# Moving the root product of a relational graph layer into its tile loop, with packed step words and contiguous step tables

### What does this kernel compute?

```python
def _rgcn_layer(x, src, dst, edge_type, w_rel, root, bias):
    seg = dst * NUM_REL + edge_type
    sums = segment_sum(x[src], seg, N * NUM_REL)
    cnt = segment_sum(ones, seg, N * NUM_REL)
    mean = (sums / maximum(cnt, 1.0)[:, None]).reshape(N, NUM_REL, -1)
    return einsum('nrd,rdo->no', mean, w_rel) + x @ root + bias

h = maximum(_layernorm(x), 0.0)
edge_type = argmax(edge_attr[:, 16:26], axis=1)
y = relu(_rgcn_layer(h, src, dst, edge_type, w_rel1, root1, b1))
x = x + _rgcn_layer(y, src, dst, edge_type, w_rel2, root2, b2)
x = x + attention(relu(_layernorm(x)), ...)     # GATv2, not touched by the change
```

### What does the change do?

The root product and the bias leave the prologue and `NextRows`. In both passes each tile now also loads its own 120 rows from the gather table (`own`), transposes them behind the ten relations' means, and multiplies them as an eleventh block of weights, followed by the bias row. The prologue loads x straight into `A`, where it stays as the residual; the first pass no longer touches `A`, its relu reads the product from PSUM. Step tables are laid out with consecutive steps along a partition, so their way to DRAM is contiguous, and the group number and the ring place share one word: the group in the low 10 bits, the place above them. The prologue makes its tables earlier and reads them back under the later stores.

```diff
@@ prologue, tables @@
-link(v.tensor_scalar(qtab[:, 0, :], gs[:, :], 1.0, None, ALU.add))
-link(v.tensor_scalar(qtab[:, 1, :], ring[:, 0, :], float(G * W), None, ALU.mult))
+link(v.tensor_scalar(ring[:, 0, :], ring[:, 0, :], float(G * W * QPACK), 1.0, ALU.mult, ALU.add))
+link(v.tensor_tensor(qtab[:, :], ring[:, 0, :], gs[:, :], ALU.add))
@@ prologue, tables to DRAM (and eight more like it) @@
-sp.dma_start(base_dram.rearrange("(c p) -> p c", p=P), tabf[:, :]).then_inc(s_step, 16)
+sp.dma_start(base_dram.rearrange("(p c) -> p c", p=P), tabf[:, :]).then_inc(s_step, 16)
@@ prologue, order of VectorE's extra work @@
-                            if b == 4:
-                                counted(1, gs, QCOLS, ALU.is_lt)
-                            if b == 5:
-                                counted(2, lw, WCOLS, ALU.is_le)
-                            if b == 6:
-                                counted(3, gt, SCOLS, ALU.is_lt)
-                            if b == 7:
-                                tables()
+                            if b == TABLES_AT - 1:
+                                counted(1, gs, snum, QCOLS, ALU.is_lt)
+                                counted(2, lw, snumw, WCOLS, ALU.is_le)
+                                counted(3, gt, snums, SCOLS, ALU.is_lt)
+                                tables()
+                                dve.wait_ge(s_src, 16)
+                                link(v.tensor_copy(srcc, raws[:, :]))
@@ prologue, ScalarE @@
-                        load_x(0)
...
-                        load_x(1)
+                        for b in range(NB):
+                            load_x(b)                # straight into A_all
...
-                            if 1 <= b <= NB:
-                                turned(2 * b - 2)
-                                turned(2 * b - 1)
-                            if b >= 2:
-                                out_rows(2 * b - 4)
-                                out_rows(2 * b - 3)
@@ prologue, TensorE @@
-                                t.matmul(to, ht[p % 2][:, q * TN:(q + 1) * TN], wt[:, :], start=True, stop=False)
-                                last = t.matmul(to, ones[0:1, 0:TN], brow[0:1, :], start=False, stop=True)
@@ both passes, SyncE @@
+                            if k == 0:
+                                sp.dma_start(own[odd][:, :], table[ds(n * TN, TN), 0:D]).then_inc(s_sr[odd], 16)
@@ both passes, VectorE @@
-                            at, width = part * 4 * TN, 4 * TN if part < 2 else 2 * TN
+                            at, width = part * 4 * TN, 4 * TN if part < 2 else 3 * TN
...
-                            if here and k == 4:
+                            if here and k == 4 and not first:
                                 dve.wait_ge(s_m, n + 1)
                                 to = A_all[0:TN, ds(n * D, D)]
                                 v.tensor_tensor(to, to, po, ALU.add).then_inc(s_add, 1)
@@ both passes, TensorE @@
+                                t.transpose(pT[2][:, 2 * TN:3 * TN], own[odd][:, :], ident[0:TN, 0:TN]).then_inc(s_t, 1)
...
-                                for r in range(NREL):
-                                    last = t.matmul(po, St[:, r * TN:(r + 1) * TN], wrel[:, r * D:(r + 1) * D], start=(r == 0), stop=(r == NREL - 1))
-                                last.then_inc(s_m, 1)
+                                for r in range(NREL + 1):
+                                    t.matmul(po, St[:, r * TN:(r + 1) * TN], wrel[:, r * D:(r + 1) * D], start=(r == 0), stop=False)
+                                t.matmul(po, ones[0:1, 0:TN], brow[0:1, :], start=False, stop=True).then_inc(s_m, 1)
...
-                groups = load(pe, PE_, qgroup, UN * i, UN, GROUPS)
-                rings = load(pe, PE_, qring, UN * i, UN, (QSLOTS - 1) * G * W)
+                packed = load(pe, PE_, qgroup, UN * i, UN, PTOP)
...
-                                    gp1, to = count(groups[k]), within(rings[k], (QSLOTS - 1) * G * W)
+                                    gp1, to = count(packed[k]), within(packed[k] >> 10, (QSLOTS - 1) * G * W)
@@ NextRows @@
-                    v.tensor_scalar(self.hn[odd][:, 0:D], A_all[0:TN, ds(n * D, D)], 0.0, None, ALU.max).then_inc(self.s_hn, 1)
-                if here and k == 9:
...
-                    v.tensor_copy(self.ht[:, :], self.ptr).then_inc(self.s_ht, 1)
...
-                    v.tensor_tensor(A_all[0:TN, ds(n * D, D)], self.po, self.xt[odd][:, :], ALU.add).then_inc(self.s_y, 1)
+                    nc.vector.tensor_scalar(self.hn[odd][:, 0:D], self.po, 0.0, None, ALU.max).then_inc(self.s_add, 1)
...
-                    t.transpose(self.ptr, self.hn[odd][:, 0:D], ident[0:TN, 0:TN]).then_inc(self.s_t, 1)
...
-                    t.matmul(self.po, self.ht[:, :], self.wt[:, :], start=True, stop=False)
-                    t.matmul(self.po, self.ones[0:1, 0:TN], self.brow[0:1, :], start=False, stop=True).then_inc(self.s_m, 1)
...
-                    sp.dma_start(self.xt[odd][0:rows, :], x[ds(n * TN, rows), :]).then_inc(self.s_x[odd], 16)
```

More of the change, by code:

```diff
@@ L76 @@
 QTOP = (QSTEPS - 1) * SLOT
+QPACK = 1024
+PTOP = (QSLOTS - 1) * G * W * QPACK + GROUPS
 XROWS = N - (QT - 1) * TN
@@ L79 @@
 NB = QT // BT
+HB = 4
+TABLES_AT = 4
 LOCALS = 16
@@ L93 @@
 assert E == TILES * P and TILES == GROUPS * G and GROUPS == ROUNDS * SLOTS and TILES == CH * CT
+assert GROUPS < QPACK and PTOP < 2 ** 24
 assert UN * READ_AT >= GROUPS - 1 + ALOOK and UN == ALOOK and QROUNDS == READ_AT + QT - 1 and QT == NB * BT
@@ L279, in prologue @@
                 tabf = sbuf(st, "tabf", [P, SCOLS])
-                qtab = sbuf(st, "qtab", [P, 2, QCOLS], I32)
+                qtab = sbuf(st, "qtab", [P, QCOLS], I32)
                 qtabf = sbuf(st, "qtabf", [P, QCOLS])
                 wtab = sbuf(st, "wtab", [P, WCOLS], I32)
[L283 to L290, removed]
+                hb = [sbuf(st, f"t1_h{k}", [TN, BT * W]) for k in range(HB)]
+                stat = [sbuf(st, f"t1_st{b}", [TN, BT, nc.vector.BN_STATS_DIM]) for b in range(NB)]
+                mv = [sbuf(st, f"t1_mv{b}", [TN, BT, 2]) for b in range(NB)]
+                rs = [sbuf(st, f"t1_rs{b}", [TN, 3, BT]) for b in range(NB)]
                 eps = sbuf(st, "t1_eps", [P, 1])
@@ L320, in _, with store @@
                         rels.fetch(sp, 0, 1)
-                        for b in range(NB):
+                        def store(b):
                             sp.wait_ge(s_hn, b + 1)
                             sp.dma_start(htab[0][b * BT * TN:(b + 1) * BT * TN, :].rearrange("(i p) w -> p i w", p=TN),
[L324 to L327, removed]
@@ L328, in _ @@
-                        sp.wait_ge(s_tab, 1)
[L329 to L333, removed]
-                            sp.dma_start(base_dram.rearrange("(c p) -> p c", p=P), tabf[:, :]).then_inc(s_step, 16)
[L335 to L338, removed]
+                                         hb[b % HB][:, :].rearrange("p (i w) -> p i w", w=W)).then_inc(s_out[b % HB], 16)
@@ new lines, in _ @@
+                        for b in range(TABLES_AT):
+                            store(b)
+                            if b == 0:
+                                sp.dma_start(raws[:, :].rearrange("p (c j) -> p c j", j=P), src.rearrange("(c p j) -> p c j", c=CT, p=CH)).then_inc(s_src, 16)
+                        sp.wait_ge(s_tab, 1)
+                        sp.dma_start(qstep_dram[0:QPLANE].rearrange("(p c) -> p c", p=P), qtab[:, :]).then_inc(s_step, 16)
+                        sp.dma_start(qstep_dram[QPLANE:].rearrange("(p c) -> p c", p=P), wtab[:, :]).then_inc(s_step, 16)
@@ new lines, in _ @@
+                        sp.dma_start(qbase_dram.rearrange("(p c) -> p c", p=P), qtabf[:, :]).then_inc(s_step, 16)
+                        sp.dma_start(base_dram.rearrange("(p c) -> p c", p=P), tabf[:, :]).then_inc(s_step, 16)
+                        sp.dma_start(attcol_dram.rearrange("(p c) -> p c", p=P), tab[:, 4, :]).then_inc(s_step, 16)
+                        for k in range(4):
+                            plane = step_dram[1].rearrange("s k -> (s k)")[k * PLANE:(k + 1) * PLANE]
+                            sp.dma_start(plane.rearrange("(p c) -> p c", p=P), tab[:, k, :]).then_inc(s_step, 16)
@@ L345, in _ @@
[L345 to L349, removed]
+                        for b in range(TABLES_AT, NB):
+                            store(b)
+                            if b in (6, 7):
+                                sp.wait_ge(rels.s_used, b - 5)
+                                rels.fetch(sp, 1, b - 6)
+                            if b == 8:
+                                sp.wait_ge(s_step, 176)
+                                for to, of in ((qgroup, qstep_dram[0:QPLANE]), (qlast, qstep_dram[QPLANE:]), (attcol, attcol_dram)):
+                                    sp.dma_start(to, of.rearrange("(a s) -> a s", a=1)).then_inc(s_step, 16)
```

(173 more changed lines are left out.)

129 lines of the change are left out of this document (36 added, 93 removed).

### Where does the old version spend its time?

The page is one execution under the profiler, slowest core; times in us unless marked ns, Lnnn a source line. Parts: engine busy times, 40 slices in busy tenths (PEclk is TensorE's granted clock), DMA queues, the critical chain, the costliest instruction groups (busy, mean ns, idle before and its releaser), DMA issues. The chain is left out here.

```text
span 16954.4 us, 280061 instructions
## 1 busy us (share of the span) xinstructions
PE 10332.8 (61%) x59599; PEld 9330.2 (55%) x59600; DVE 7921.4 (47%) x17429; ACT 2060.0 (12%) x5956; POOL 8999.8 (53%) x9486
## 2 busy tenths in 40 slices
PE   4555556666666555455666656665666666666666
PEld 3555556666666544445555555554555555555555
DVE  2444334444444433333454544554455555555556
ACT  1000000000000000000000000001333333333332
POOL 1555555555555454455555555554555555555555
PEclk6777777777777766667777777777777788778888
DMA  3444334334333322223433333334666666666666
GB/s 72 105 102 102 72 67 81 80 80 80 79 80 80 69 54 53 53 57 61 80 77 78 77 77 77 78 78 101 168 178 178 180 184 177 180 178 182 182 178 183
DMA packets 1435273, 1822.83 MB, mean 108 GB/s; under 512 B 381400, under 2 KB 1000240, under 8 KB 1428502
## 3 DMA queue, kind: packets, MB, share of 16 engines
q1 hardware_dynamic: 912640, 881.78, 20.7%
q0 software_dynamic: 300000, 634.20, 18.9%
q10 hardware_dynamic: 222113, 300.75, 5.8%
HBM read 1355.30 MB, written 458.67 MB: 107 GB/s over the span
## 5 line engine op out<-in xcount | busy, mean ns | idle before, releaser
L694 POOL DMA_INDIRECT p_g<-htab,p_i x6250 | 5919.4, 947 | 5247.5 <-ACT p_i L711 3470.6
L907 PE MATMUL p_pg<-p_g,p_oh 128*120 x33600 | 5751.3, 341 | 4504.9 <-DVE p_acc L847 2373.8
L907 PEld LDWEIGHTS p_pg<-p_g,p_oh 128*120 128x120 f32 x33600 | 5334.8, 241 | 4870.8 <-issue 4856.9
L1285 POOL DMA_INDIRECT a_g<-xlw,a_i x3125 | 2987.2, 956 | 2268.4 <-SPq L1329 1254.6
L847 DVE SCALAR_TENSOR_TENSOR p_acc<-p_acc,cont,p_pg 120x129 f32<-120x129 f32 x3360 | 1166.9, 347 | 5555.4 <-remote 3286.8
L791 DVE SCALAR_TENSOR_TENSOR p_oh<-key,qbase,p_cols 128x600 f32<-128x600 f32 x3370 | 2818.5, 837 | 27.1 <-issue 16.7
L1747 PE MATMUL a_pg<-a_v,a_into 128*128 128x132 f32 x7000 | 1172.2, 326 | 834.5 <-DVE A L1672 514.8
L711 ACT ACTIVATE p_i<-src_i 128x5 int32 (+1 forms) x1240 | 258.8, 209 | 10850.3 <-PE p_pg L907 6711.2
L1747 PEld LDWEIGHTS a_pg<-a_v,a_into 128*128 128x128 f32 x7000 | 1061.1, 232 | 905.9 <-issue 881.9
L1758 PE MATMUL a_px<-a_g,ident 128*128 x1450 | 813.0, 650 | 613.2 <-issue 316.1
L1672 DVE TENSOR_TENSOR A<-a_pg,A 128x132 f32 x700 | 203.3, 290 | 1860.8 <-remote 1480.9
(11 more groups left out here) (233 smaller groups left out, 7217.2 us busy)
## 6 DMA issues: line engine op xcount, KB each, us to landing
a_xj<-xjw ACTq DMA_DIRECT2D x725, 330.0 KB
xjw<-a_g SPq DMA_DIRECT2D x625, 330.0 KB
partial<-p_acc SPq DMA_DIRECT2D x3360, 60.5 KB
a_dst<-in_dst_dram SPq DMA_DIRECT2D x625, 320.0 KB
p_s<-partial SPq DMA_DIRECT2D x2100, 60.5 KB
p_g<-htab,p_i POOLq DMA_INDIRECT x6250
a_g<-xlw,a_i POOLq DMA_INDIRECT x3125
a_xr<-xrw ACTq DMA_DIRECT2D x728, 66.0 KB
```

Source lines behind the costliest of these rows:

```text
L694: pool.indirect_dma_start(gath[:, (k * G + q) * W:(k * G + q + 1) * W], None, table, bass.IndirectOffsetOnAxis(ap=stage[k][:, q:q + 1], ax ...
L907: last = t.matmul(pg[k % 2], onehot[b][:, q * KW:(q + 1) * KW], gath[:, ds(to + q * W, W1)], start=(q == 0), stop=(q == G - 1))
L1285: pool.indirect_dma_start(gbuf[k][:, q * W:(q + 1) * W], None, xlw, bass.IndirectOffsetOnAxis(ap=stage[k][:, q:q + 1], axis=0)).then_inc(s ...
```

### What were the times without the change?

| | |
|---|---|
| time, median of 3 | 16954.11 us |
| the profiled execution's own time | 16956.19 us |
| its span | 16954.4 us |
| PE busy in the span | 10332.8 us (61%) |
| DVE busy | 7921.4 us (47%) |
| POOL busy | 8999.8 us (53%) |
| 283 to 345 us: DMA engines' mean busy share, rate | 0.83, 30 GB/s |
| 345 to 2400 us (first pass, no tile work): granted clock | 0.71 |
| 2450 to 5700 us (first pass, with tile work) | 0.77 |
| 5900 to 8150 us (second pass, no tile work) | 0.68 |
| 8250 to 11200 us (second pass, with tile work) | 0.75 |

### What happened to the run time?

Change in run time: +0.43%.

The changed kernel takes 17010.9 us (median of 15 runs, 16971.31 to 17068.92) against 16942.02 us before (15 runs, 16911.18 to 16987.14): ratio 1.0043, 95% interval 1.0031 to 1.0054. It is slower by 0.4%, where 185 us less were forecast (16770 us from 16954).

A forecast was written before the change was run, and what follows sets the result against it. In the passes TensorE's products and VectorE's sums alternate, neither engine full, so small work partly hides. From 16954 us, 165 us (prologue) and 20 us (passes) were taken off: 16769 us, predicted as 16770, between 16650 and 16880 us.

The forecast's parts named there:

- The prologue: Stretch before the first relational pass: the pass was to start near 180 us instead of 345 us, 165 us saved.
- the two relational passes: Both passes, about 5.5 ms each: together 20 us gained, after 60 us counted lost in the second pass.
- The relief: Both passes: fewer VectorE operations in the first, half as many table loads on TensorE; together 80 us gained.
- the tables: Prologue: counting and the step tables, in one piece with the casts, add about 45 us of VectorE.
- what is left up to the last store: Prologue: its fifteen batches at about 8 us each (statistics, seven row activations, a store), 120 us in all.
- The second pass's added transpose, product and bias row: Second pass, per tile: some 1.7 us, 180 us of TensorE if none hid; a third counted, 60 us lost.
- the operations that VectorE loses in the first pass: First pass: two VectorE operations of 0.27 us fewer in each of 105 tiles, at most 60 us gained.
- the halved table loads: Passes: half the TensorE table loads against one shift per step, 336 rounds; at most 100 us gained, 50 us counted.
- The way to the other side: Second pass's 180 us paid in full, loads and shifts cost 170 us more, against 165 us saved: 17140 us; slower 0.03.

### Why was the prediction wrong?

The forecast was 16770 us, by 165 us saved in the prologue and 20 us in the two relational passes. The kernel took 17010.9 us, against 16942.0 us before. Two terms of the passes failed. The place of VectorE's loops in its program was put at nothing, unsaid, and cost 159 us. And a relief of 80 us was counted that the passes did not show.

**The main cause** is none of the work that was priced. The change took 69 instructions out of VectorE's program ahead of the second relational pass. The two long loops of that pass, 272 and 315 instructions an iteration and unchanged in number, thereby stood at other places in VectorE's instruction stream, and there they were loaded anew: five instruction packets of 8 KB came per iteration, and VectorE waited 3.5 and 2.9 us at the loop branch instead of 0.2 us. With 69 empty instructions put ahead of the pass, and nothing else, the changed kernel took 16660.7 us, less than the kernel before on the same chip (16755.5 us; ratio 0.9947); with 128 of them the reloads stayed and it took 16819.7 us. The placement costs 159 us of the time. The kernel before, given 187 empty instructions, became 1.4% slower, with the same reloads. With VectorE's waits at the branch go the sums and one-hot matrices that TensorE waits for. In the tile loop of the version with 128, 3460 us long (8077 to 11537 us), TensorE idled 1275.6 us before its step products:

```profile
L857 PE MATMUL p_pg<-p_g,p_oh 128*120 x9580 | 1602.9, 332 | 1275.6 <-DVE p_acc L793 909.2 <-issue 334.0 <-DVE p_oh L737 19.1
```

In the version with 69 the same loop took 3355 us (8003 to 11358 us), and TensorE idled 1169.9 us:

```profile
L857 PE MATMUL p_pg<-p_g,p_oh 128*120 x9580 | 1603.7, 332 | 1169.9 <-DVE p_acc L793 777.2 <-issue 346.1 <-DVE p_oh L737 26.9
```

The products' busy time is the same; the 105 us more of the loop are the 106 us more of idle time, and they end with VectorE's sum.

How the place decides, the runs show only by their points. With 1891 and 2888 instructions ahead of the two loops the page has 296 packets on queue 14 and the branches waited about 0.2 us. With 1822 and 2819, with 128 more than that, and with 256 more (the kernel before with its 187), it has 652 to 655 packets, and they waited 3.5 to 3.6 and 2.7 to 2.9 us. Counted from the changed kernel's places, 69 on there were no reloads, and 128 and 256 on there were. A rule behind these points was not shown.

**The prologue**, a saving of 165 us: right. The first sum of the first pass moved from 365.8 to 194.5 us, 171 us. Its parts came out near as well: the tables, counted as 45 us, held the row stores up for 39 us (81.3 to 120.6 us), and what is left up to the last store at 170.3 us is 131 us where 120 were counted.

**The second pass's added transpose, product and bias row**, counted as 60 us of 180 us of TensorE's time: right in kind and nearly in size. With them taken out the changed kernel was 77 us faster, and with the placement healed 0.44%, about 74 us.

**The relief**, 30 us (what the sum leaves, of at most 60) for the operations that VectorE loses in the first pass and 50 us for the halved table loads, together 80 us over both passes: too high. TensorE's table loads did fall by half, in the first pass's tile stage from 355 us (192 loads) to 180 us (96 loads) by the traces. VectorE even lost three small operations a tile there, where two were counted (3101 to 2796 instructions in the stage), and 45 us of busy time. But the first pass gained 40 us in a pair of traces from one chip and 69 us in another pair, and the second pass gained nothing that can be seen. With the loops held and the own-row work out, the second pass was still some 45 us longer than before in the one pair of traces (5803 against 5758 us), although no reloads are in it. That remainder is left open: the shift that unpacks the ring place in each step is in it and was not tried alone, and single traces of a stage differ by a few tens of us.

**The way to the other side** named in the prediction was that the added work in the second pass is paid in full, and the shifts too. The kernel did end on that side, but not that way: the added work, its loads with it, cost under half of its 180 us.

The sum as measured: with its loops held the changed kernel is 95 us faster than the kernel before on the same chip. The prologue alone gives 171 us, so the rest takes about 76 us more, where 20 less were forecast: 77 us are the added own-row work, and the relief of 80 us nets to about nothing. By the ratio 0.9947 that kernel would take about 16852 us on the chip of the forecast (an estimate), inside the stated 16650 to 16880 us. The placement then takes back 159 us, which leaves 64 us more than before (16819.7 against 16755.5 us), 0.38%, in agreement with the 0.43% measured for the changed kernel itself. The step that failed most is that only the work of each engine was counted, and not where VectorE's loops of the second pass stand in its program; before the change they had run without reloads (branch waits of 0.19 and 0.25 us).
